# Stage boundaries, tile order and unused matmuls in a four-sublayer kernel

## The edit

At the start of the 4-bit feed-forward GpSimd makes the low halves of the gate and up columns first and those of the down columns after the inverse deviation; unused matmuls stand before the first transposes and behind them; the second block's transposes stand between the two halves of the first block's matmuls; VectorE makes that block's low halves before it decodes the next group. The codes of group 0 are loaded ahead of a residual. In the latent attention tiles "a" 0 to 3 and "p" 3 change places, with the operations of ScalarE and VectorE that belong to them; five unused matmuls stand behind "s" 0 and 1, one in front of each of the first 12 "a" tiles, and three in front of each "v" tile. Behind the attention's last matmul stand 18 unused ones, and in the sparse feed-forward 2 before the transposes, 2 after the first, 6 after the second; ScalarE's table is loaded at the end of the attention's block.

```diff
@@ -199,7 +199,7 @@
         normed_done, turned_done = s.sem("normed_done"), s.sem("turned_done")
         hi_done, lo_done = s.sem("hi_done"), s.sem("lo_done")
         dve_step = s.sem("dve_step")
-        w_hi_done, w_lo_done = s.sem("w_hi_done"), s.sem("w_lo_done")
+        w_hi_done, w_lo_done, first_down_lo = s.sem("w_hi_done"), s.sem("w_lo_done"), s.sem("first_down_lo")
         gate_done, up_done = s.sem("gate_done"), s.sem("up_done")
         gelu_done, product_done = s.sem("gelu_done"), s.sem("product_done")
         h_hi_done, h_lo_done = s.sem("h_hi_done"), s.sem("h_lo_done")
@@ -219,10 +219,13 @@
 
         @block.gpsimd
         def _(pool):
+            def first_low(cols):
+                return pool.tensor_tensor(w_lo[0][:, 1, cols], weight[:, 1, cols], w_hi[0][:, 1, cols].bitcast(F32), ALU.subtract)
+
             pool.wait_ge(w_hi_done, 2)
-            pool.tensor_tensor(w_lo[0][:, 1, :], weight[:, 1, :], w_hi[0][:, 1, :].bitcast(F32),
-                               ALU.subtract).then_inc(w_lo_done, 1)
+            first_low(slice(0, 4 * FP4_GROUP)).then_inc(w_lo_done, 1)
             inverse_deviation(pool, norm, LATE, 1)
+            first_low(slice(4 * FP4_GROUP, FP4_COLS)).then_inc(first_down_lo, 1)
 
             inverse_deviation(pool, norm, EARLY, 2)
 
@@ -285,12 +288,10 @@
             token_moments(dve, norm, LATE, TILES, 1)
             dve.wait_ge(norm.rstd_done, 2)
             scale(1)
+            low(1)
             prepare(1, 0)
-            prepare(1, 1)
             for n in range(STEPS):
                 group, tb = divmod(n, BLOCKS)
-                if n == 0:
-                    low(1)
                 for c in range(2):
                     chunk = 2 * n + c
                     dve.wait_ge(up_done, chunk + 1)
@@ -300,6 +301,9 @@
                         dve.wait_ge(h_lo_done, chunk - 1)
                     dve.tensor_tensor(hidden[:, c, :], gelu[:, c, :], up_ps[c][:],
                                       ALU.mult).then_inc(product_done, 1)
+                    if chunk == 0:
+                        dve.wait_ge(first_down_lo, 1)
+                        prepare(1, 1)
                 for c in range(2):
                     dve.wait_ge(h_hi_done, 2 * n + c + 1)
                     dve.tensor_tensor(h_lo[:, n % 2, c, :], hidden[:, c, :],
@@ -361,9 +365,16 @@
 
         @block.tensor
         def _(pe):
+            def keep_warm(count):
+
+                for _ in range(count):
+                    pe.matmul(up_ps[1][:, 0:P], ident[:], ident[:], start=True, stop=True)
+
             def turn(tb):
                 for j in range(SUB):
                     i = SUB * tb + j
+                    if tb == 0:
+                        keep_warm(2)
                     if tb:
                         pe.wait_ge(lo_done, i - SUB + 1)
                         pe.wait_ge(normed_done, i - SUB + 1)
@@ -391,12 +402,15 @@
                             last = matmul3(pe, ps[:], w_hi[b][:, kt % 2, at:at + P], w_lo[b][:, kt % 2, at:at + P],
                                            feat_hi[:, kt, cols], feat_lo[:, kt, cols], kt == 0, kt == KT - 1)
                         last.then_inc((gate_done, up_done)[part], 1)
+                    if n == 0 and c == 0:
+                        turn(1)
 
             def down(n):
                 b = n // BLOCKS % 2
                 if n == 0:
 
                     pe.wait_ge(lo_done, TILES)
+                    pe.wait_ge(first_down_lo, 1)
                 pe.wait_ge(h_hi_done, 2 * n + 2)
                 pe.wait_ge(h_lo_done, 2 * n + 2)
                 for j in range(SUB):
@@ -410,8 +424,8 @@
                     last.then_inc(down_done, 1)
 
             turn(0)
+            keep_warm(8)
             gate_up(0)
-            turn(1)
             for n in range(STEPS):
                 if n + 1 < STEPS:
                     gate_up(n + 1)
@@ -1030,11 +1044,11 @@
                 if c + 3 < ROUNDS:
                     sp.wait_ge(kq_ps, PAIRS_OF_KEYS * (c + 2))
                     load(c + 3)
-                if c:
-                    load_residual(c - 1)
                 if c == LAST - 1:
                     sp.wait_ge(kq_ps, PAIRS_OF_KEYS * ROUNDS)
                     load_codes(sp, fp4, codes, scales, 0)
+                if c:
+                    load_residual(c - 1)
                 if c + 1 < ROUNDS:
                     blocks_of_chunks(c + 1, c + 2 if c + 2 < ROUNDS else None)
             load_residual(ROUNDS - 1)
@@ -2091,8 +2105,8 @@
 
 
 
-        FIRST = [("p", 0), ("p", 1), ("p", 2), ("s", 0), ("s", 1), ("p", 3), ("a", 0), ("a", 1), ("a", 2), ("s", 2), ("v", 0),
-                 ("a", 3), ("p", 4), ("a", 4), ("v", 1), ("a", 5), ("p", 5), ("a", 6), ("s", 3), ("v", 2), ("a", 7), ("s", 4),
+        FIRST = [("p", 0), ("p", 1), ("p", 2), ("s", 0), ("s", 1), ("a", 0), ("a", 1), ("p", 3), ("s", 2), ("a", 2), ("a", 3),
+                 ("v", 0), ("p", 4), ("a", 4), ("v", 1), ("a", 5), ("p", 5), ("a", 6), ("s", 3), ("v", 2), ("a", 7), ("s", 4),
                  ("v", 3), ("a", 8), ("top", 0), ("s", 5), ("v", 4), ("a", 9), ("v", 5), ("a", 10), ("v", 6), ("a", 11),
                  ("v", 7)]
         SPREAD_AFTER = {12: 6, 13: 7, 14: 8, 17: 9, 19: 10, 21: 11}
@@ -2220,8 +2234,8 @@
             copy_spread(0)
             copy_spread(1)
             high_rotated(2)
+            copy_spread(2)
             high_rotated(3)
-            copy_spread(2)
             copy_values(0)
             high_rotated(4)
             copy_values(1)
@@ -2276,6 +2290,7 @@
                     sparse.high_weights(act, 0, (i - 22) // 4)
             high_output(QUADS - 2)
             high_output(QUADS - 1)
+            act.preload_act_table(ACT.Silu)
 
         @block.vector
         def _(dve):
@@ -2382,11 +2397,13 @@
             low_rotated(0)
             low_rotated(1)
             multiply(2)
-            multiply(3)
-            low_rotated(2)
             for i in range(A_TILES):
                 maximum(i)
                 if i == 0:
+                    low_rotated(2)
+                if i == 1:
+                    multiply(3)
+                if i == 2:
                     low_rotated(3)
                 if i in (3, 5):
                     multiply((i + 5) // 2)
@@ -2465,6 +2482,8 @@
                 pe.wait_ge(lat_lo_done, i // SUB + 1)
                 if i >= 2:
                     pe.wait_ge(val_copied, i - 1)
+                for _ in range(3):
+                    pe.matmul(sums[i % 2][:], latent.hi[:, 0:P], latent.hi[:, 0:TB], start=True, stop=True)
                 cols = slice(i * P, (i + 1) * P)
                 matmul3(pe, sums[i % 2][:], lat_hi[KV_ROWS, cols], lat_lo[KV_ROWS, cols],
                         latent.hi[KV_ROWS, wv], latent.lo[KV_ROWS, wv], True, True).then_inc(val_done, 1)
@@ -2492,6 +2511,8 @@
                 if i % 4 == 0:
                     pe.wait_ge(spread_copied, 3 * quad + 2 + half)
                 wait_ring(pe, "a", i)
+                if i < LEAD:
+                    pe.matmul(ring_of("a", i)[:, 0, :], latent.hi[:, 0:P], latent.hi[:, 0:TB], start=True, stop=True)
                 for e in range(2):
                     last = pe.matmul(ring_of("a", i)[:, e, :], q_pairs[rows_of(e), at, t * P:(t + 1) * P],
                                      k_pairs[rows_of(e), at, half * TB:(half + 1) * TB], start=True, stop=True)
@@ -2559,11 +2580,12 @@
             for b in range(BLOCKS):
                 latents(b)
             keep_warm(4)
+            WARM_AFTER = {("p", 0): 6, ("p", 2): 4, ("s", 0): 1, ("s", 1): 4}
             step = {"p": project, "s": spread, "v": value, "a": query_scores, "b": key_scores, "top": turn_top}
             for kind, i in FIRST:
                 step[kind](i)
-                if (kind, i) in (("p", 0), ("p", 2)):
-                    keep_warm(6 if i == 0 else 4)
+                if (kind, i) in WARM_AFTER:
+                    keep_warm(WARM_AFTER[kind, i])
             for n, tiles in enumerate(STEPS1):
                 for kind, i in tiles:
                     step[kind](i)
@@ -2573,6 +2595,7 @@
                 weigh_values(i // 2, i % 2)
             for quad in range(QUADS):
                 project_output(quad)
+            keep_warm(18)
 
 
 def sparse_feed_forward(nc, ident, norm, latent, sparse, x_own, region, att_hi, att_lo, halves, out, stored):
@@ -2629,8 +2652,6 @@
 
         @block.scalar
         def _(act):
-            act.preload_act_table(ACT.Silu)
-
             def high_weights(g, part):
                 if g >= 2:
 
@@ -2783,6 +2804,11 @@
 
         @block.tensor
         def _(pe):
+            def keep_warm(count):
+
+                for _ in range(count):
+                    pe.matmul(down_ps[0][:], w_hi[0][:, 0, 0:P], w_hi[0][:, 0, 0:DIM], start=True, stop=True)
+
             def turn(t):
                 pe.wait_ge(normed_done, t + 1)
                 for kt in range(KT):
@@ -2817,8 +2843,11 @@
```

(3 more changed lines are left out.)

## The program it belongs to

```python
x = x + delta_attention(layernorm(x))      # 6 heads, gated delta rule
x = x + nvfp4_feed_forward(layernorm(x))   # 4-bit codes and scales; gelu(gate) * up, then down; 4096 wide
x = x + latent_attention(layernorm(x))     # q, k, v from 64-wide latents, rotary, 16 heads, softmax
x = x + sparse_feed_forward(layernorm(x))  # silu(gate) * up, the 2 largest of each 4 kept, then down; 2048 wide
# latent attention
q = (x @ wq_d @ wq_u); k = (x @ wkv_d @ wk_u); v = (x @ wkv_d @ wv_u)
attn = softmax(rope(q) @ rope(k).T * scale); out = (attn @ v) @ wo
```

## Where the time went without the edit

| what | value |
|---|---|
| median of three runs | 1077.21 us |
| the profiled execution's own time, and its span | 1082.1 us, 1079.9 us |
| TensorE busy | 974.0 us (90%) |
| VectorE, ScalarE, GpSimd busy | 710.7, 353.0, 153.1 us |
| spans of the eight cores | 1067.1 to 1079.9 us |
| mean granted clock of TensorE, by core | 0.928 to 0.941 |
| 4-bit feed-forward, latent attention, sparse feed-forward begin near | 326, 867, 994 us |

### Its profile

One profiled execution on the slowest core, in us unless ns is written; L12 is line 12 of the kernel. 1 busy time (PEld: TensorE's weight loads), 2 busy tenths in 40 slices (PEclk: granted clock), 3 DMA queues, 4 the chain that ended last, 5 costly groups with the idle time before them and its releaser, 6 DMA issues. The chain is left out here.

```text
span 1079.9 us, 13385 instructions; the slowest of 8 cores (1067.1 to 1079.9 us)
## 1 busy us (share of the span) xinstructions
PE 974.0 (90%) x5194; PEld 794.2 (74%) x5194; DVE 710.7 (66%) x1115; ACT 353.0 (33%) x552; POOL 153.1 (14%) x277
## 2 busy tenths in 40 slices
PE   4996628897886999999999999999999988997998
PEld 4884427776775788888888888888888865554997
DVE  6587786666576766656766666766663577575764
ACT  2565424322222222222222212222212243675541
POOL 0001388768202000000000000000000014000000
PEclk9997859999898999999999999999999995798787
DMA  5136322313207312221012221022000030203500
GB/s 157 37 120 189 79 39 63 66 31 93 49 20 179 92 42 59 59 59 46 17 56 59 59 59 38 21 59 59 1 1 1 1 127 0 79 2 113 200 2 19
DMA packets 48063, 66.20 MB, mean 61 GB/s; under 512 B 21344, under 2 KB 34944, under 8 KB 46336
## 3 DMA queue, kind: packets, MB, share of 16 engines
q1 hardware_dynamic: 47712, 64.83, 21.5%
q10 hardware_dynamic: 288, 0.52, 0.1%
HBM read 57.72 MB, written 7.60 MB: 60 GB/s over the span
## 5 line engine op out<-in xcount | busy, mean ns | idle before, releaser
L301 DVE TENSOR_TENSOR fp_hidden<-fp_gelu,fp_up 128x512 f32<-128x512 f32 x64 | 43.8, 686 | 127.5 <-PE fp_up L76 127.5
L348 ACT ACTIVATE fp_gelu<-fp_gate 128x512 f32<-128x512 f32 x64 | 38.1, 598 | 256.5 <-PE fp_gate L76 256.4
L274 DVE TENSOR_TENSOR k_stream<-k_stream,fp_down 128x512 f32<-128x512 f32 x128 | 87.6, 686 | 43.3 <-PE fp_down L76 41.6
L74 PE MATMUL fp_gate<-fp_feat_hi,fp_w_hi 128*128 128x512 f32 x256 | 101.4, 396 | 8.4 <-POOL fp_w_lo L223 4.5
L75 PE MATMUL fp_gate<-fp_feat_lo,fp_w_hi 128*128 128x512 f32 x256 | 101.0, 395 | 0.0
L76 PE MATMUL fp_gate<-fp_feat_hi,fp_w_lo 128*128 128x512 f32 x256 | 101.0, 394 | 0.0
L76 PE MATMUL fp_up<-fp_feat_hi,fp_w_lo 128*128 128x512 f32 x256 | 99.6, 389 | 0.0
L75 PE MATMUL fp_up<-fp_feat_lo,fp_w_hi 128*128 128x512 f32 x256 | 99.6, 389 | 0.0
L74 PE MATMUL fp_up<-fp_feat_hi,fp_w_hi 128*128 128x512 f32 x256 | 99.6, 389 | 0.0
L74 PE MATMUL fp_down<-fp_w_hi,fp_h_hi 128*128 128x512 f32 x256 | 99.6, 389 | 0.0
L75 PE MATMUL fp_down<-fp_w_lo,fp_h_hi 128*128 128x512 f32 x256 | 99.6, 389 | 0.0
(11 more groups left out here) (366 smaller groups left out, 2133.8 us busy)
## 6 DMA issues: line engine op xcount, KB each, us to landing
f_early<-codes SPq DMA_DIRECT2D x8, 768.0 KB
f_early<-scales SPq DMA_DIRECT2D x8, 768.0 KB
fp_words<-codes SPq DMA_DIRECT2D x8, 768.0 KB
fp_scale<-scales SPq DMA_DIRECT2D x8, 768.0 KB
k_stream<-w_sparse SPq DMA_DIRECT2D x4, 1024.0 KB, 8.8
la_first<-w_sparse SPq DMA_DIRECT2D x4, 1024.0 KB, 7.9
k_home<-w_sparse SPq DMA_DIRECT2D x4, 1024.0 KB, 7.3
f_early<-qkv SPq DMA_DIRECT2D x6, 576.0 KB, 6.9
```

What stands on the lines that cost most here:

```text
L74: pe.matmul(out, w_hi, x_hi, start=start, stop=False)
L274: dve.tensor_tensor(tile, tile, down_ps[j][:], ALU.add).then_inc(added, 1)
L301: dve.tensor_tensor(hidden[:, c, :], gelu[:, c, :], up_ps[c][:], ALU.mult).then_inc(product_done, 1)
L348: act.activation(gelu[:, c, :], gate_ps[c][:], ACT.Gelu_apprx_tanh).then_inc(gelu_done, 1)
```

## On the chip

The kernel now needs 0.53% more time.

The changed kernel takes 1084.3 us, the kernel before 1076.9 us (medians of 20 executions each); the ratio is 1.0053, 95% interval 1.0035 to 1.007: slower by half a per cent.

What follows compares the result with a forecast made beforehand. TensorE was taken to bound almost the whole kernel, waiting at three boundaries and then running at half clock; gains of 8.5 + 3 + 3, about 14.5 us of 1077.21, gave 1063 us, range 1055 to 1073 us.

Steps and rivals of the forecast that it cites:

- the attention's term: Latent attention, about 895 to 932 us: full clock gains more than 41 extra matmuls cost (up to 11 us); 3 us gained.
- The forecast's rival: Attention: clock stays at half, extra matmuls cost 18 to 22 us, kernel ends near 1085 us; chance of slower 0.07.
- The 4-bit boundary: Start of the 4-bit feed-forward: both token blocks start earlier, 7 us, plus 1 to 2 for the clock; 8 to 9 us.
- The boundary to the sparse feed-forward: Start of the sparse feed-forward: half-speed stretch of some 6 us shrinks to half if the filler holds the clock; 3 us.

## Review

### Why the prediction was wrong

Forecast were 1063 us (1055 to 1073); measured were 1084.3 us.

**The main cause.** The 41 unused matmuls among the attention's first tiles cost the slowest core some 20 us. With them taken out and everything else as changed the kernel took 1063.8 us, against 1085.0 us with them on the same chip (1063.5 against 1082.6 us by the three fastest executions of each); before took 1075.5 us there.

**The step that failed** is the attention's term: full clock gives back up to half of the stretch at half clock, 41 more matmuls cost at most 0.28 us each, 3 us are left as a gain. It missed three ways.

- *The price of one.* It was read from a row of six unused matmuls one behind the other. Here they stand in groups of one and three between matmuls that use 64 of the array's 128 rows, and they use all 128. Each group costs its own matmuls and 0.59 us of pauses around it, most of them where the form changes. At half clock, a round of a value tile and a score tile took 1.71 us without unused matmuls, 2.73 us with one, 3.58 us with three and 4.60 us with four in two groups; that is 0.72 us for each, where matmuls of one form start 0.43 us apart. At full clock the round with four took 2.64 us, still more than the 1.71 us at half clock without them. Half-row matmuls start 0.23 us apart there, so a round without unused ones would take 0.92 us by estimate, and each of the four cost some 0.43 us, not 0.28. So there was nothing to win: the stretch from the attention's first spread (tile "s" 0) to its first key score (tile "b" 0) took 30.5 us before, mostly at half clock, 28.3 to 29.1 us in the new order of tiles without unused matmuls, and 32.8 us with them on the cores whose clock held. From the first spread to the kernel's end such a core took 179.2 to 179.7 us, and without the 41 every core took 176.9 to 178.3 us. The Trainium skill, page "TensorEngine Tiling (Array Packing)", section "Tiling Modes", says that changing the tiling mode drains the TensorE; the trace agrees, with weight loads that no longer run ahead at each change and 0.59 us for a change and back at half clock.
- *The clock did not hold on all cores.* In one traced execution it was at half for 6.8 us of the attention on three cores, for some 25 us on three, and for 54.6 us on two. The same stretch took 32.8, about 39 and 50.1 us on them. The forecast knew one clock for all. The unused matmuls did put off the fall: without them it came at most 5.0 us after the first spread on every core, with them 7.7 to 40 us after it.
- *The slowest core decides.* In 18 executions of the changed kernel 31 of the 144 cores took 1076 us or more, and 16 of the executions had at least one such core. The kernel waits for the worst of eight. The median core lost too: on the chip where most runs were made it took 1069.5 us before, 1068.0 us with the whole change, and 1059.3 us with the 41 left out.

**The way to the other side was named.** The forecast's rival, that the clock stays at half, each unused matmul costs double (0.45 to 0.55 us) and the kernel ends near 1085 us, is in kind what happened on the slowest core; all that is slower had a chance of 0.07. That one core in eight is enough was not in that chance. That its number is met is partly luck: the price in a round was higher, 0.72 us, and 41 times that is 29.5 us, but the stretch grew by only 21.5 us. One reason is that the clock fell 7.7 us after the first spread and not 4.2 us after it; another is that the unused matmuls filled waits: without them TensorE stood idle for 3.2 us of the stretch, with them for 0.3 us.

**The 4-bit boundary** was forecast at 8 to 9 us and gave 6.7 us alone (1068.8 us against 1075.5 us). The second block begins 13.0 us after the first, where it was 16.8 to 20.7 us: this part is right. The first block, forecast to begin 1 us earlier, mostly began later: its first gate matmul came 5.8 to 8.3 us after the stage's first conversion, against 6.7 us on all cores before. GpSimd's two thirds took 3.93 us, not 3.3. It came after 5.8 us where the clock was full there, after some 7 us with 3.4 us of half clock, and after 7.9 to 8.3 us with 6.8 us; before, half clock made no difference to it. So the unused matmuls in front of the transposes probably delay these and with them the conversions; they were not taken out by themselves.

**The boundary to the sparse feed-forward** was forecast at 3 us. Its filler gave about 2 us in the stage (72.6 to 73.0 us against 70.7 to 70.9 us). The term is right in kind and a little large.

**From part to part.** From 1075.5 us the 4-bit start alone takes off 6.7 us; the rest of the change without the 41 unused matmuls takes off another 5.0 (1068.8 to 1063.8); the 41 put 21.2 back: 1085.0 us. Of the 5.0 us the filler at the sparse boundary gives about 2 and the new order of tiles about 2: it shortened the stretch from first spread to first key score from between 30.5 and 31.6 us to between 28.3 and 29.1 us. The forecast had no term for the order.

What makes the clock of one core fall 32 us after the attention's start, of others 48 us and of others 62 us after it, with the same instructions, stays open. So does the part of the five unused matmuls behind the spreads, which were not taken out by themselves, and what the earlier load of codes does.

### What to carry to other kernels

Price a filler matmul where it is to stand: a full-row one among half-row matmuls costs its own time and a pause on either side, so leave it out, or try one in the form of its neighbours, which was not tried here. Compare the stretch with fillers at full clock to the stretch without them at half clock; if the first is no shorter, as here with 32.8 against 28.3 to 29.1 us, the filler loses even where the clock holds. On eight cores read the spans of all cores over several executions, not the page of one: a median core that gets a little faster and a tail that grows make a slower kernel. Fillers in true idle time at a stage boundary paid here, by about 2 us at one of them.

### What the hardware showed that was not expected

The granted clock can stay at 1.2 GHz while TensorE hardly idles. In one execution of the changed kernel the slowest core's clock was at 0.50 for 54.6 us, of which its TensorE was busy 53.8 us, from 915 to 920 us for 5.00 of 5.00 us; of its 159 matmuls in that time 106 used 64 or 32 of the array's rows. On another core of the same execution the same instructions ran at full clock for some 30 us longer. The Trainium skill, page "TensorE: Matmul & The Clock Gate", section "Part 1: The HAM clock gate (the "warmup" mystery)", says that being throttled is the default and activity releases it. Here the page and the measurement differ, and the measurement decides: in these 54.6 us TensorE worked almost without a pause, and the throttle was not released.

There is a third level, 0.81. In two runs on another chip, which left out a part of the unused matmuls, two cores of one die had it for 163 us of the 4-bit stage (573 matmuls in 150 us against 663) and ended some 20 us late; the other two cores of that die stayed at 1.00. In the kernel before, two cores of each die had it in the sparse stage, where it cost 7 to 9 us. The same page, same section, describes a peak-current limit that takes a whole die to 13/16 of the clock. The level agrees, 13/16 is 0.81; that it holds the whole die does not agree with these traces, and the measurement decides. In other executions on that chip all four cores of the die were long (1081.9 to 1085.1 us in one of them); of these there is no trace. What sets it off was not tried.
